# Layer 1's gate from a tangent of half its argument, and other durations in the plan

## What was changed

The gate silu(g) * u is written as (tanh(g/2) + 1) * g * 0.5 * u. ScalarE computes the tangent, and VectorE takes two dependent operations instead of one. Four entries of DUR are other numbers: the scores and the gate on ScalarE, the sum of products of a gathered group (th) on ScalarE, and the gate on VectorE.

```diff
--- before.py
+++ after.py
@@ -76,9 +76,9 @@
     PE=dict(kv=3.9, X=1.45, Q=4.1, p1=1.0, mt=0.7, s=1.6, r=1.5, w=2.4, t=0.5, o=0.75, y=1.1, h0=2.0, y0=3.7, q1=4.6, sm1=1.25,
             gu1=4.9, y1=2.1, lg2=2.6, gu2=3.95, y2=2.4, K3=3.9, V3=6.4, q3=3.7, co=8.8, tp=3.0, o3=9.5, y3=2.0, lg3=2.2, gt3=0.6,
             be3=1.9, u3=1.9),
-    ACT=dict(kv=0.9, N2=1.2, N4=2.05, X=1.1, Q=1.35, mt=0.6, s=2.4, r=1.4, w=0.6, o=0.6, h0=1.2, q1=1.15, gu1=1.45, 
-             th=2.05, sc=0.5, lg2=1.4, gu2=1.1, K3=1.3, V3=1.2, q3=1.55, co=1.0, tp=0.5, o3=1.1, lg3=0.6, gt3=0.6),
-    DVE=dict(kv=3.1, N1=2.05, N3=0.97, p1=1.45, t=0.64, y=0.43, h0=0.7, y0=0.43, sm1=3.9, gu1=0.69, mu=1.25,
+    ACT=dict(kv=0.9, N2=1.2, N4=2.05, X=1.1, Q=1.35, mt=0.6, s=2.25, r=1.4, w=0.6, o=0.6, h0=1.2, q1=1.15, gu1=0.65, 
+             th=2.75, sc=0.5, lg2=1.4, gu2=1.1, K3=1.3, V3=1.2, q3=1.55, co=1.0, tp=0.5, o3=1.1, lg3=0.6, gt3=0.6),
+    DVE=dict(kv=3.1, N1=2.05, N3=0.97, p1=1.45, t=0.64, y=0.43, h0=0.7, y0=0.43, sm1=3.9, gu1=1.4, mu=1.25,
              ew=0.41, ad=1.6, ga=0.42, Q=5.6, lg2=5.0, gu2=0.69, y2=1.5, ks3=2.95, vs3=2.9, tp=3.8, y3=0.85, l3=1.0, lg3=6.5,
              be3=1.9, u3=0.98),
     POOL=dict(bo=3.2, gf=5.1, ad=0.8, bo3=5.6))
@@ -1296,7 +1296,7 @@
 
             def gate1(c, m):
                 eng.wait_ge(f1_g, 4 * c + m + 1)
-                act(sg1, bank(6), ACT.Silu).then_inc(f1_sg, 1)
+                act(sg1, bank(6), ACT.Tanh, scale=0.5).then_inc(f1_sg, 1)
 
             def top1(c):
                 eng.wait_ge(f1_sc, c + 1)
@@ -1585,7 +1585,8 @@
 
             def gate1(c, m):
                 eng.wait_ge(f1_sg, 4 * c + m + 1)
-                tt(hm1[:, m, :], sg1, bank(7), ALU.mult).then_inc(f1_hm, 1)
+                own.link(stt(sg1, sg1, 1.0, bank(6), ALU.add, ALU.mult))
+                stt(hm1[:, m, :], sg1, 0.5, bank(7), ALU.mult, ALU.mult).then_inc(f1_hm, 1)
 
             def top1(c):
                 eng.wait_ge(f1_tk, 4 * c + 4)
```

## The program it belongs to

```python
x = x + _L1_xattn_ref(_layernorm(x), ctx_1024, ...)
# _L1_ffn_ref, on the layer norm of x
q = (hidden_states @ w_queries.T).reshape(b, t, 2, h, n)
sim = jnp.einsum('btphn,hkpn->pbthk', q, keys)
...
scores, pos = jax.lax.top_k(all_scores, k)
...
ew = jnp.einsum('btd,bthkd->bthk', hidden_states, down_embed[indices])
ew = jax.nn.silu(ew) * jax.nn.softmax(scores, axis=-1)
experts_states = jnp.einsum('bthk,bthkd->btd', ew, up_embed[indices])
mlp = jax.nn.silu(hidden_states @ w_gate.T) * (hidden_states @ w_up.T) @ w_down.T
return mlp + experts_states
```

## Baseline

| what | value |
|---|---|
| median of 3 runs | 1711.65 us (1710.94 to 1725.33) |
| profiled execution | 1712.93 us |
| its span in the profile | 1710.9 us |
| TensorE busy | 1319.3 us, 77% |
| VectorE busy | 1130.0 us, 66% |
| ScalarE busy | 811.2 us, 47% |
| GpSimd busy | 689.1 us, 40% |
| chain that ended last | TensorE 37%, VectorE 26%, GpSimd 11%, ScalarE 11%, issue 8%, DMA 5% |

### Profiler output for the unedited kernel

The page is one execution under the profiler, slowest core; times in us unless marked ns, Lnnn a source line. Parts: engine busy times, 40 slices in busy tenths (PEclk is TensorE's granted clock), DMA queues, the critical chain, the costliest instruction groups (busy, mean ns, idle before and its releaser), DMA issues.

```text
span 1710.9 us, 18805 instructions
## 1 busy us (share of the span) xinstructions
PE 1319.3 (77%) x5858; PEld 662.7 (39%) x5858; DVE 1130.0 (66%) x2929; ACT 811.2 (47%) x2052; POOL 689.1 (40%) x705
## 2 busy tenths in 40 slices
PE   5789886757788686548576678677879979887998
PEld 3245443332344343214223433433534434533444
DVE  5541417689997968997999897995632543526275
ACT  2245442756658676457485658558225320210010
POOL 2000000388888888658868788882000100100000
PEclk8699898967999797678778789799889989898999
DMA  6000000376557678636647776762010211021000
GB/s 233 7 1 1 10 1 7 85 173 167 167 163 169 180 173 215 148 98 175 179 124 213 172 186 169 185 178 68 7 16 1 77 41 32 1 50 44 1 13 25
DMA packets 59380, 169.07 MB, mean 99 GB/s; under 512 B 15632, under 2 KB 20304, under 8 KB 58640
## 3 DMA queue, kind: packets, MB, share of 16 engines
q0 software_dynamic: 40960, 134.25, 31.1%
q1 hardware_dynamic: 18320, 33.61, 6.3%
HBM read 163.00 MB, written 4.82 MB: 98 GB/s over the span
## 4 chain that ended last, share of the span: by engine, by line
PE 37%; DVE 26%; POOL 11%; ACT 11%; issue 8%; DMA 5%; SPq 1%; DVEq 0%; POOLq 0%; ACTq 0%
POOL bufR L1826 9%; PE psum L1159 5%; PE psum L1025 4%; DVE bufR L1389 4%; DVE bufB L1516 3%; ACT bufR L1184 3%; PE psum L1103 2%; PE psum L1037 2%; ACT bufR L1256 2%; PE psum L1082 2%; DVE x_sb L1407 2%; PE psum L829 2%; PE psum L952 2%; PE psum L960 2%; PE psum L853 2%
## 5 line engine op out<-in xcount | busy, mean ns | idle before, releaser
L1826 POOL DMA_INDIRECT bufR<-in_table,rowid x512 | 549.5, 1073 | 228.9 <-issue 122.1
L1184 ACT ACTIVATE bufR<-bufR 128x256 f32<-128x256 f32 x512 | 205.7, 405 | 100.5 <-DVE bufR L1389 99.8
L1389 DVE TENSOR_TENSOR bufR<-bufR 128x1024 f32<-128x1024 f32 x128 | 163.4, 1279 | 36.4 <-DMA bufR<-in_table,rowid 36.4
L829 PE MATMUL psum<-bufB 32*128 32x308 f32 x768 | 100.7, 602 | 99.6 <-DVE bufB L1516 81.2
L1025 PE MATMUL psum<-xtf,wf 128*128 128x512 f32 x320 | 154.6, 628 | 24.1 <-DVE x_sb L1452 11.4
L1516 DVE TENSOR_REDUCE bufB<-psum 128x8 f32<-128x1232 f32 x96 | 137.8, 1436 | 40.8 <-PE psum L829 40.5
L1853 POOL TENSOR_TENSOR x_sb<-x_sb,wattn 128x256 f32<-128x256 f32 x16 | 11.0, 730 | 308.6 <-DMA wattn<-in_attn 185.1
L1452 DVE TENSOR_TENSOR x_sb<-x_sb,psum 128x256 f32<-128x256 f32 x128 | 50.6, 416 | 105.5 <-PE psum L960 69.5
L1846 POOL TENSOR_TENSOR x_sb<-x_sb,wattn 128x256 f32<-128x256 f32 x32 | 24.7, 804 | 232.5 <-DMA wattn<-in_attn 155.1
L1786 DVE SCALAR_TENSOR_TENSOR x_sb<-psum,bufR,x_sb 128x256 f32<-128x256 f32 x128 | 61.9, 484 | 77.1 <-PE psum L1159 70.4
L1256 ACT ACTIVATE bufR<-psum 128x1024 f32<-128x1024 f32 x96 | 92.9, 1019 | 35.9 <-PE psum L855 35.6
(11 more groups left out here) (236 smaller groups left out, 2580.5 us busy)
## 6 DMA issues: line engine op xcount, KB each, us to landing
bufR<-in_table,rowid POOLq DMA_INDIRECT x512, 4.4
wf<-in_ffn SPq DMA_DIRECT2D x2, 2304.0 KB, 15.2
bufR<-in_ffn SPq DMA_DIRECT2D x1, 2696.5 KB, 16.1
wattn<-in_attn SPq DMA_DIRECT2D x4, 641.0 KB, 5.8
wf<-in_rope SPq DMA_DIRECT2D x4, 512.0 KB, 7.0
bufB<-in_ffn SPq DMA_DIRECT2D x1, 2048.0 KB, 8.5
scr_corr<-bufR SPq DMA_DIRECT2D x16, 128.0 KB, 2.4
bufR<-scr_corr SPq DMA_DIRECT2D x4, 512.0 KB
```

Of the source, the lines that this page charges most:

```text
L829: ins = mm(psum[:, z, 0:PAR * S], q[r, g, i * P:(i + 1) * P], keysm[r, g, b, :, 0:S], start=True, stop=True)
L1184: own.mark(act(row, row, ACT.Identity, accum_out=dots[:, g % 4, j:j + 1]))
L1389: tt(rows, rows, cast(xg[c % 2][:, i, :].unsqueeze(1), [P, GRP, D]), ALU.mult).then_inc(f1_mu, 1)
L1826: eng.indirect_dma_start(ring[:, s * GRP + j, :], None, io["table"], bass.IndirectOffsetOnAxis(ap=rowid[c % 2][:, at + j:at + j + 1], axis ...
```

## Timing with the edit

The kernel now needs 0.77% more time.

The kernel takes 1726.92 us (median of 16 runs, 1719.24 to 1737.84), beside 1713.0 us for the kernel before in the same sessions. The ratio is 1.0077, with a 95% interval of 1.0055 to 1.0099: about 13 us slower.

The account below looks back on a forecast made before the run. VectorE was taken to bound much of layer 1, with the gather setting the pace between. Gaining 11 us and losing 6 gave 5 us faster, 1706 us, with 20 us either way for the order; range 1684 to 1728 us.

Parts of the forecast that it names:

- 11 us gained from table loads: ScalarE's gates in layer 1: perhaps a third of 33 us of removed table loads lies on the path, 11 us.
- 6 us lost to VectorE: Layer 1's 16 gates: a second dependent product adds 11 us on VectorE, of which perhaps 6 us shows in the time.
- zero, give or take 20, for the order: Layers 1 to 3: new durations may reorder queries, gates and gathers; the rows can't price it, 20 us left either way.
- the gate was to free TensorE sooner: Layer 1's gates: latency falls from 1.28 + 0.60 + 0.68 to about 0.60 + 0.7 + 0.7 us, freeing TensorE half a microsecond sooner.
- 26 loads less: ScalarE's gates in layer 1: 14 table loads in front and about 12 behind go away, 26 x 1.28 = 33 us.
- a third of their 33 us: ScalarE in layer 1: it has slack in most windows, so perhaps 11 us of the removed loads lies on the path.
- The route to the other side: Layer 1: new order delays index arithmetic or attention, the gather starts late in two chunks, 11 us paid in full; about 1725 us.

## Afterwards

### Why the prediction was wrong

The prediction was 1706 us; the kernel takes 1727 us, or 1725 us against the 1711.65 us that I began with (ratio 1.0077). Its sum was 11 us gained from table loads, 6 us lost to VectorE, and zero, give or take 20, for the order. It forecast 5 us less and the kernel took 13 more; the range of 1684 to 1728 us holds that only by the allowance for the order. The steps that failed: the order's effect was put at nothing and measured 0.65%, 11 us lost; the 11 us from table loads measured nothing; and, smaller, the gate was to free TensorE sooner, while TensorE waits longer for it.

**The main cause is one number of the plan.** The change tells the scheduler that ScalarE's sum of products for a group of gathered rows takes 2.75 us instead of 2.05. With that entry alone changed and the gate as before, the kernel is 0.95% slower (interval 0.63% to 1.28%); with the other three entries alone it is no slower (ratio 0.9984, 0.9957 to 1.0012); with 3.4 instead it is 1.52% slower. All four together, with the old gate, give 1722.99 us, 0.65% above before, most of the measured 0.77%. My step, that nothing in the rows could price the order and that it would cost zero in the mean, missed. The trace of the kernel before did have something to judge the entry by. This is one group's work on ScalarE, from the first of its four sums to its tangent:

```profile
903.77 0.42 ACT L1184 ACTIVATE bufR<-bufR 128x256 f32<-128x256 f32 x1
...
905.50 0.20 ACT L1186 ACTIVATE thalf<-dots 128x4 f32<-128x4 f32 x1
```

It takes 1.93 us. Over all 128 groups of that trace the median is 1.94 us and the mean 2.07 us (13 of them have a table load in front of the tangent). So 2.05 was right in the mean and 2.75 wasn't.

**How it costs.** Layer 1 works on chunks of 512 tokens. Its gather can't go on to the next chunk before that chunk's queries, ranking and index arithmetic are done, and these wait for an attention and for a place on VectorE. Two kernels with spliced orders and the gate of before show in which stretch the loss arises: new order up to the last index computation of chunk 2 and that of before behind it, 1720.89 us (ratio 1.0053, 1.0026 to 1.0081); the reverse, 1716.07 us (1.0022, 1.0000 to 1.0044). So by these ratios some two thirds arise ahead of those indices; the intervals overlap, and the medians differ by 4.8 us. The start of the copy of chunk 2's queries out of PSUM, first in the kernel before, then after the change:

```profile
688.14 1.06 ACT L1295 ACTIVATE bufR<-psum 128x512 f32<-128x512 f32 x2
```

```profile
709.08 1.07 ACT L1295 ACTIVATE bufR<-psum 128x512 f32<-128x512 f32 x2
```

They are 20.9 us later. The queries of chunk 1 are too, 407 against 392 us, with 11 groups of gathered rows added up by then instead of 9: the scheduler now takes a group's way to the end for longer and lets more of the gathered work go ahead of the queries. That this displacement makes the loss is argued from the traces and the splice; no run moved the queries by themselves. The row numbers then come late, and GpSimd stands still for 15.5 us up to that time, as its rows after the change show:

```profile
738.86 1.90 POOL L1827 DMA_INDIRECT bufR<-in_table,rowid  x1 [3.83 <-DVE x_sb L1408]
760.06 0.72 POOL L1841 TENSOR_TENSOR half_sum<-half_sum,bufR 128x256 f32<-128x256 f32 x1 [15.54 <-ACT bufR L1193]
763.14 1.19 POOL L1827 DMA_INDIRECT bufR<-in_table,rowid  x1 [2.36 <-DVE x_sb L1408]
```

The first wait ends with a weighted row of ScalarE, and the last one not with the row numbers but with the adding-up of a group, which VectorE does right behind them (row numbers, and the last of the three additions):

```profile
759.67 0.23 DVE L1620 TENSOR_SCALAR rowid<-bufR 128x128 uint32<-128x128 f32 x1
...
761.88 0.48 DVE L1408 SCALAR_TENSOR_TENSOR x_sb<-bufR,ew,x_sb 128x256 f32<-128x256 f32 x1
```

In the kernel before, the same sequence is there, 15 us earlier (744.91 and 747.12 us, first issue at 748.38 us). Late indices and a place of the ring that comes free late are thus not separate here: both stand behind VectorE's ranking and index arithmetic. Chunk 1's last rows are asked for at about the time of before (745 against 743 us), chunk 2's first 15 us later (763 against 748 us). GpSimd isn't idle for longer here than before, when it had waited in smaller pieces between 700 us and 750 us (two of 7.6 us and one of 3.3 us the longest); the same stretch of work, in which VectorE is busy for 53.3 of 57 us before and for 48.8 of 51 us after (from the queries to the row numbers), only comes later.

The second mechanism is the ring, 20 places for five groups of four rows. A group's rows are held from the gather until they are added up, and the order adds them later: the mean from the product's start to the end of VectorE's adding rose from 10.5 to 12.0 us, and in the last chunk from 9.3 to 11.5 us, whose gather takes 202 us instead of 194. VectorE waits less for the tangent (29.1 to 7.9 us), which is what the longer number asked for, and more for gathered rows (36.4 to 60.4 us). With the late part of the new order alone the hold in the last chunk is the same 11.5 us, and the kernel is 0.22% slower, with an interval of 0 to 0.44%. Its last tile is 8.7 us late, but its span only 3.0 us longer, so the work behind layer 1 makes up for most of it. A longer hold goes with a larger loss: told as 3.4 us, the entry put the mean at 13.8 us and the loss at 1.52%, while chunk 2's queries came no later than with 2.75 (706 us). How much of the loss is late indices and how much is the hold stays open.

**The table loads were counted well and valued wrongly.** I counted 26 loads less; the change has 23 less (101 to 78), and 27 less in the order of before. I put a third of their 33 us on the path. With the tangent, one VectorE product and the order of before the kernel takes 1710.3 us beside 1711.35 us (ratio 1.0002, 0.9984 to 1.0021): nothing. In that run ScalarE's gates wait for TensorE's products instead, 19.5 us in 9 cases against 8.3 us in 5 before (27.4 us in 9 in the changed kernel). The third was a guess: that ScalarE had slack spoke for less, and no row said what the gates would wait for once the loads were gone.

That tangent and exponential share a table is told by the Trainium skill, "ScalarE: Activation LUTs", section "Table sets: the hidden batching unit". The traces agree: in the kernel with the tangent no load stands between the gate at 310.36 us and the exponential at 311.60 us. The Trainium skill, "ScalarE: Activation LUTs", section "What ACT_TABLE_LOAD costs", gives 1283 ns for the load, as every one of these rows has, and about 2.66 us for a switch with its drain. The second figure doesn't hold here: in the kernel before, the load ahead of the first exponential behind a gate, at 306.88 us, starts 0.02 us after the activation before it, and the next activation starts 1.29 us later, so a switch costs 1.3 us on ScalarE in this trace.

**The second VectorE operation was sized about right.** I put 6 of its 11 us into the time. In the order of before, the kernel with it takes 1714.83 us and without it, all else the same, 1710.3 us: 4.5 us, uncertain by a few. The step beside it failed: I had the gate's own latency falling and TensorE's next gate freed half a microsecond sooner. TensorE waits longer for the gate's product instead. Its row before, and with the new gate in the order of before:

```profile
L991 PE MATMUL psum<-xtf,wf 128*128 128x512 f32 x128 | 73.8, 730 | 11.8 <-DVE bufR L1588 6.8 <-DVE bufR L1583 4.8
```

```profile
L991 PE MATMUL psum<-xtf,wf 128*128 128x512 f32 x128 | 74.7, 737 | 20.2 <-DVE bufR L1589 15.3 <-DVE bufR L1583 4.8
```

With the tangent and one product this wait is 7.7 us. The latency had been added up from durations, without the wait for a place on VectorE: from ScalarE's load or activation to VectorE's last product a gate takes 4.9 us in the mean before and 5.8 us with the new gate.

**The route to the other side came near, and its number in part by luck.** It had 1725 us: an order that delays the index arithmetic behind VectorE's longer queue, with a gather that starts late in two chunks, and the extra operation paid in full. In the trace the row numbers of chunks 1 and 2 are written 11 and 15 us later (496.5 to 507.7 us, 744.9 to 759.7 us). I had held it for the less likely case and put the order's mean effect at zero. Two parts of it were wrong. The delay doesn't need the longer queue: with the gate of before and the new durations the row numbers are still 6 and 11 us late. And of the operation's 11 us, 4.5 show.

The two parts, 0.65% for the plan and 0.26% for the gate, add up to 0.91%, within the intervals of the measured 0.77%.

### What to carry to other kernels

A duration in a scheduler's table isn't a margin: told as too long, it can lend its item's chain a priority that another chain needs, here the queries and indices on which the next chunk's gather hangs, and it holds buffers longer. Measure the item over all its occurrences before its entry is changed. Change one entry at a time, and splice two orders at a cut to find the stretch that loses. Before time is credited for work taken off an engine, look at what that engine would wait for at the same place: here it was TensorE's product, and 30 us of ScalarE were worth nothing.

### What was not expected

- The three other durations reorder all engines of layer 1 too, and change nothing that can be measured (0.9984, 0.9957 to 1.0012). One entry of four set the time.
- ScalarE's busy time fell by 30.4 us and the kernel became slower. With the gate alone VectorE's wait for the tangent fell from 29.1 to 18.3 us, and its wait for gathered rows rose from 36.4 to 48.6 us.
- The issue of a gather took longer in the kernels that lost: a mean of 1104 ns after the change against 1073 ns before, 15.6 us over 512 issues. The tangent with one product, which isn't slower, has 1091 ns, and the kernel with 3.4 in the entry, the slowest, 1084 ns, so it isn't what separates them. In the traces the issues that run beside a group's product on VectorE are the long ones: 1.22 us in the mean before and 1.33 us after, the others 0.99 us in both. That is a coincidence in time; no run here tests which delays which.
- Open: the sum of products alone cost 0.95% and all four durations 0.65%, with intervals that overlap; and no run moved the queries or the groups ahead of them by themselves.
